# A gated graph update: its weights prepared in the stages ahead, its normalisation moved into the tile loop

## The edit

- The weights of the gated update are loaded in `message_tables`, into space that the sums of the messages take later, and are fused and split in `message_edges` ahead of its loop; the split weights are kept. The clearing of the sums stands behind it.
- The split bias lies in one tile of 35 rows (high parts in rows 0 to 2, low parts in rows 32 to 34, zeros between), and one product adds it where two did.
- The layer norm's mean and scale are kept from `message_tables`, not made again. `prepare` goes from VectorE to ScalarE.
- The result's moments are made in the loop, for four tiles at a time, with a square root on ScalarE; normalising, gamma, the residual and the statistics for the experts follow per tile, six tiles behind. The passes behind the loop and the statistics at the start of `experts` go.

```diff
 def message_tables(k):
+                load_weights(k, sp, update_loaded, [
+                    (w_hh, chunks(t["w_hh_t"])), (w_ih, chunks(t["w_ih_t"])), (w2, chunks(t["w2"])), (b2, t["b2_two"])])
...
             def _(dve):
                 step = Steps(dve, dve_step)
+                nc.vector.memset(bias, 0.0).then_inc(cleared, 1)
 def message_edges(k):
             def _(dve):
                 nc.vector.memset(msg[:, :, :, D:], 1.0).then_inc(prepared, 1)
+                nc.vector.memset(k.bias_two[:].bitcast(F32), 0.0).then_inc(cleared, 1)
+                dve.wait_ge(own_high, 1)
+                nc.vector.tensor_tensor(k.own_l[:], w_hh, k.own_h[:].bitcast(F32), ALU.subtract).then_inc(split, 1)
+                dve.wait_ge(fused, 1)
...
+                dve.wait_ge(split, 2 * KC + 2)
                 nc.vector.memset(acc[:], 0.0).then_inc(prepared, 1)
...
             def _(pe):
-                pe.wait_ge(prepared, 1)
+                for m in range(KC):
+                    for c in range(KC):
+                        nc.tensor.matmul(k.ps[:, 2 * m, :], w2[:, c, bass.ts(m, P)], w_ih[:, c, WIDE_COLS],
+                                         start=c == 0, stop=c == KC - 1)
...
+                pe.wait_ge(split, 2 * KC + 2)
+                pe.wait_ge(prepared, 2)
 def gated_update(k):
             def _(dve):
-                emit_norm(k, dve, st, mv, S["stats_ready"], S["sqrt_ready"], step)
...
-                def prepare(i, o):
-                    nc.vector.tensor_scalar(both[:, o, 0:D], k.xs[:, bass.ts(i, D)], mv[:, 0, bass.ds(i, 1)],
-                                            mv[:, 4, bass.ds(i, 1)], ALU.subtract, ALU.mult)
...
-                    link(4, nc.vector.tensor_tensor(new[:, o, :], new[:, o, :], xn, ALU.add))
-                    link(5, nc.vector.bn_stats(nst[:, o, :], new[:, o, :]))
-                    nc.vector.tensor_scalar(st[:, bass.ts(i, 6)], nst[:, o, :], 1.0, None, ALU.mult)
-                    nc.vector.tensor_scalar(outv[:, bass.ts(i, D)], new[:, o, :], 1.0, None,
-                                            ALU.mult).then_inc(S["finished"], 1)
-                staggered(dve, [(prepare, 0), (low_part, 1), (update, 2)])
-                emit_moments(k, dve, st, mv, S["tile_var"], S["tile_sqrt"], step)
...
+                    link(4, nc.vector.tensor_tensor(y, new[:, o, :], xn, ALU.add))
+                    link(5, nc.vector.bn_stats(st[:, bass.ts(i, 6)], y))
+                    dve.sem_inc(S["finished"], 1)
+                def moments(i, slot):
+                    span = batch(i, slot)
+                    if span is None:
+                        return
...
+                    link(nc.vector.tensor_tensor(dif, s4[:, :, 1], s4[:, :, 4], ALU.subtract))
...
+                    nc.vector.tensor_scalar(eps, var, EPS, None, ALU.add).then_inc(S["tile_var"], 4)
+                def refine(i, slot):
...
+                    dve.wait_ge(S["tile_sqrt"], first + 4)
+                    link(nc.vector.reciprocal(rstd, rstd))
...
+                def finish(i, slot):
+                    y, xsl = outv[:, bass.ts(i, D)], k.xs[:, bass.ts(i, D)]
+                    nc.vector.scalar_tensor_tensor(out=y, in0=y, scalar=mv[:, 0, bass.ds(i, 1)], in1=gamma[:],
+                                                   op0=ALU.subtract, op1=ALU.mult).then_inc(S["centred"], 1)
...
+                    nc.vector.scalar_tensor_tensor(out=xsl, in0=y, scalar=mv[:, 4, bass.ds(i, 1)], in1=xsl,
+                                                   op0=ALU.mult, op1=ALU.add).then_inc(S["whole"], 1)
+                    nc.vector.bn_stats(k.stats[:, bass.ts(i, 6)], xsl).then_inc(S["counted"], 1)
+                staggered(dve, [(low_part, 1), (update, 2), (moments, 2), (refine, 3), (finish, 6)])
             def _(act):
+                def prepare(i, slot):
+                    nc.scalar.activation(both[:, slot, 0:D], k.xs[:, bass.ts(i, D)], ACT.Identity,
+                                         bias=k.mv[:, 2, bass.ds(i, 1)], scale=k.mv[:, 4, bass.ds(i, 1)])
+                    nc.scalar.copy(both[:, slot, 2 * D:2 * D + BIAS_LOW + 1:BIAS_LOW], full[:, bass.ds(i, 1), :].rearrange(
+                        "p i c -> p (i c)"))
+                    nc.scalar.activation(both[:, slot, D:2 * D], k.sums[:, bass.ds(i * W, D)], ACT.Copy,
+                                         scale=inv[:, bass.ds(i, 1)]).then_inc(S["normed"], 1)
+                def root(i, slot):
...
+                    act.wait_ge(S["tile_var"], first + 4)
+                    nc.scalar.activation(mv[:, 4, bass.ds(first, count)], mv[:, 3, bass.ds(first, count)],
+                                         ACT.Sqrt).then_inc(S["tile_sqrt"], 4)
-                staggered(act, [(copy_turned, 0), (gates, 1)])
+                staggered(act, [(prepare, 0), (copy_turned, 1), (root, 3), (gates, 2)])
             def _(pe):
-                        nc.tensor.matmul(out, one, bias_h[:, bias_cols], start=False, stop=False)
-                        return nc.tensor.matmul(out, one, bias_l[:, bias_cols], start=False, stop=True)
+                        return nc.tensor.matmul(out, one, k.bias_two[:, bias_cols], start=False, stop=True)
 def experts(k):
-                emit_norm(k, dve, st, mv, S["stats_ready"], S["sqrt_ready"], step)
+                emit_moments(k, dve, k.stats, mv, S["stats_ready"], S["sqrt_ready"], step)
```

More of the change, by code:

```diff
@@ L1547, in _, with raw_update_weights @@
                     last.then_inc(S["result"], 1)
+BIAS_LOW = 32
+BIAS_ROWS = BIAS_LOW + 3
+def raw_update_weights(k):
+    G = 3 * D
+    flat, at, views = k.sums, 0, []
+    for rows, width in ((P, KC * G), (P, KC * G), (P, KC * D), (P, KC * BIAS_ROWS), (BIAS_ROWS, 4 * D), (BIAS_ROWS, 4 * D)):
+        views.append(flat[0:rows, at:at + width])
+        at += width
+    assert at <= NT * (D + 1)
+    w_hh, w_ih, w2, b2, bias, bias_high = views
+    cut = "p (c n) -> p c n"
+    return (w_hh.rearrange(cut, c=KC), w_ih.rearrange(cut, c=KC), w2.rearrange(cut, c=KC), b2.rearrange(cut, c=KC), bias,
+            bias_high)
 def message_tables(k):
@@ L1555, in message_tables @@
         w, b1 = sb("w", [P, KC, 2 * D]), sb("b1", [P, D])
-        mv = sb("mv", [P, 5, NT])
+        mv = k.mv
+        w_hh, w_ih, w2, b2, bias, _ = raw_update_weights(k)
+        cleared, update_loaded = sem("cleared"), sem("update_loaded")
         xn, xt, out = (sb(n, [P, 4, D]) for n in ("xn", "xt", "out"))
@@ L1568, in _ @@
                                              (w[:, :, D:], chunks(t["w1_t"][D:, :])), (b1[:], across(t["b1"]))])
+                load_weights(k, sp, update_loaded, [
+                    (w_hh, chunks(t["w_hh_t"])), (w_ih, chunks(t["w_ih_t"])), (w2, chunks(t["w2"])), (b2, t["b2_two"])])
+                sp.wait_ge(cleared, 1)
+                for high in (0, BIAS_LOW):
+                    load_weights(k, sp, update_loaded, [
+                        (bias[high + 1:high + 2, 0:3 * D], row(t["b_ih"])),
+                        (bias[high + 2:high + 3, 0:2 * D], row(t["b_hh"][0:2 * D])),
+                        (bias[high + 2:high + 3, 3 * D:], row(t["b_hh"][2 * D:]))])
                 def store(i, o):
@@ L1654, in message_edges @@
         msg = sb("msg", [P, 2, BATCH, W])
+        w_hh, w_ih, w2, b2, bias, bias_high = raw_update_weights(k)
         started = sem("started")
+        fused, own_high, sent_high, bias_whole, bias_kept, cleared, split = (
+            sem(s) for s in ("fused", "own_high", "sent_high", "bias_whole", "bias_kept", "cleared", "split"))
+        WIDE_COLS, REST_COLS = slice(0, 2 * D), slice(2 * D, 3 * D)
         rec_landed = [sem(f"rec_landed{c}") for c in range(BSETS)]
@@ L1690, in _ @@
                 nc.vector.memset(msg[:, :, :, D:], 1.0).then_inc(prepared, 1)
+                nc.vector.memset(k.bias_two[:].bitcast(F32), 0.0).then_inc(cleared, 1)
+                dve.wait_ge(own_high, 1)
+                nc.vector.tensor_tensor(k.own_l[:], w_hh, k.own_h[:].bitcast(F32), ALU.subtract).then_inc(split, 1)
+                dve.wait_ge(fused, 1)
+                nc.vector.tensor_tensor(bias[:, WIDE_COLS], bias[:, WIDE_COLS], k.ps[0:BIAS_ROWS, 4, :],
+                                        ALU.add).then_inc(bias_whole, 1)
+                nc.vector.tensor_tensor(bias[:, REST_COLS], bias[:, REST_COLS], k.ps[0:BIAS_ROWS, 5, 0:D],
+                                        ALU.add).then_inc(bias_whole, 1)
+                for n in range(2 * KC):
+                    cols = REST_COLS if n % 2 else WIDE_COLS
+                    dve.wait_ge(sent_high, n + 1)
+                    nc.vector.tensor_tensor(k.sent_l[:, n // 2, cols], k.ps[:, n, 0:cols.stop - cols.start],
+                                            k.sent_h[:, n // 2, cols].bitcast(F32), ALU.subtract).then_inc(split, 1)
+                dve.wait_ge(bias_kept, 2)
+                nc.vector.tensor_tensor(k.bias_two[BIAS_LOW:BIAS_ROWS, :], bias[BIAS_LOW:BIAS_ROWS, :],
```

(115 more changed lines are left out.)

83 lines of the change are left out of this document (27 added, 56 removed).

## What the kernel has to compute

```python
msgs = jax.nn.silu(h @ W1.T + b1) @ W2.T + b2        # h: the two ends of an edge
agg = jax.ops.segment_sum(msgs, row, num_segments=n_nodes)
agg = agg / (cnt + 1e-08)
gi = agg @ w_ih.T + b_ih                             # 3 x 256 columns
gh = x @ w_hh.T + b_hh                               # x: layer norm of the residual
r = jax.nn.sigmoid(i_r + h_r)
z = jax.nn.sigmoid(i_z + h_z)
n = jnp.tanh(i_n + r * h_n)
x_new = (1.0 - z) * n + z * x
return gamma * (x_new - mu) / jnp.sqrt(var + 1e-05) + beta
...
x = x + _L1_gnn_ref(_layernorm(x, axis=-1), ...)
x = x + _L1_ffn_ref(_layernorm(x, axis=-1)[None], ...)
```

## Baseline

| what | value |
|---|---|
| time, median of 3 runs | 2360.08 us (2358.67 to 2363.47) |
| the profiled execution's own time | 2359.1 us |
| its span | 2357.3 us |
| mean granted TensorE clock | 0.870 |
| TensorE busy | 1825.2 us (77%) |
| VectorE busy | 1659.9 us (70%) |
| ScalarE busy | 611.7 us (26%) |
| GpSimd busy | 1473.0 us (62%) |
| GpSimd's 416 gathers of `message_edges` (line 1683) | 397.0 us busy, 137.4 us idle before them |

### Profiler output for the unedited kernel

The page is one execution under the profiler, slowest core; times in us unless marked ns, Lnnn a source line. Parts: engine busy times, 40 slices in busy tenths (PEclk is TensorE's granted clock), DMA queues, the critical chain, the costliest instruction groups (busy, mean ns, idle before and its releaser), DMA issues. The chain is left out here.

```text
span 2357.3 us, 43513 instructions
## 1 busy us (share of the span) xinstructions
PE 1825.2 (77%) x10673; PEld 1408.1 (60%) x10674; DVE 1659.9 (70%) x3778; ACT 611.7 (26%) x1217; POOL 1473.0 (62%) x1509
## 2 busy tenths in 40 slices
PE   4988842988889886597886888888876996449993
PEld 2447742666666664365645666666664775339993
DVE  6838895888888887875446767777666666686764
ACT  3320000222212221242012333333331221207661
POOL 1777775777777775877766777777772112117771
PEclk8969975888887886798988999999997998569997
DMA  3002203444444445000023444444442000332235
GB/s 113 30 23 96 89 6 98 115 112 112 112 113 112 113 112 90 5 1 1 1 63 87 106 105 105 105 105 106 104 101 51 1 0 0 125 106 81 85 87 188
DMA packets 218696, 186.67 MB, mean 79 GB/s; under 512 B 152955, under 2 KB 182909, under 8 KB 218368
## 3 DMA queue, kind: packets, MB, share of 16 engines
q0 software_dynamic: 58624, 126.32, 19.7%
q1 hardware_dynamic: 156858, 56.29, 9.7%
q10 hardware_dynamic: 3142, 3.20, 0.4%
HBM read 159.96 MB, written 25.70 MB: 79 GB/s over the span
## 5 line engine op out<-in xcount | busy, mean ns | idle before, releaser
L177 POOL DMA_INDIRECT tab_rec_src<-p_pair,p_place x392 | 426.0, 1087 | 137.8 <-issue 114.8
L966 POOL DMA_INDIRECT p_rows<-tab_gat_rows,p_rec x416 | 393.3, 946 | 145.0 <-issue 125.5
L1683 POOL DMA_INDIRECT p_rows<-tab_msg_rows,p_rec x416 | 397.0, 954 | 137.4 <-issue 125.8
L1145 PE MATMUL banks<-p_msg,p_hot 128*128 128x264 f32 x832 | 301.8, 506 | 6.9 <-DVE large L1031 6.9
L1814 PE MATMUL banks<-large,p_hot_t 128*128 x832 | 208.9, 394 | 91.3 <-DVE p_msg L1721 90.4
L1814 PEld LDWEIGHTS banks<-large,p_hot_t 128*128 128x128 f32 x832 | 150.9, 191 | 148.4 <-issue 131.7
L1721 DVE TENSOR_TENSOR p_msg<-banks,p_rows 128x512 f32<-128x512 f32 x208 | 143.0, 689 | 130.6 <-DMA p_rows<-tab_msg_rows,p_rec 127.8
L1145 PEld LDWEIGHTS banks<-p_msg,p_hot 128*128 128x128 f32 x832 | 177.4, 243 | 93.4 <-DVE large L1031 61.1
L1824 PE MATMUL banks<-p_msg,p_hot 128*128 128x257 f32 x832 | 199.4, 382 | 3.1 <-ACT p_msg L1789 3.1
L1031 DVE TENSOR_TENSOR large<-large,banks 128x264 f32 x416 | 177.7, 427 | 29.1 <-DVE large L1031 1.7
L1732 DVE TENSOR_TENSOR large<-large,banks 128x257 f32 x416 | 174.2, 419 | 29.7 <-issue 15.2
(11 more groups left out here) (484 smaller groups left out, 3951.3 us busy)
## 6 DMA issues: line engine op xcount, KB each, us to landing
p_low<-tab_low_rows SPq DMA_DIRECT2D x14, 896.0 KB
p_rec<-tab_rec_gat SPq DMA_DIRECT2D x416, 9.0 KB
p_rows<-tab_gat_rows,p_rec POOLq DMA_INDIRECT x416, 2.8
p_rec<-tab_rec_src SPq DMA_DIRECT2D x416, 1.0 KB
p_rows<-tab_msg_rows,p_rec POOLq DMA_INDIRECT x416, 2.8
tab_rec_src<-p_pair,p_place POOLq DMA_INDIRECT x392
p_w_l<-in_e_w SPq DMA_DIRECT2D x8, 512.0 KB, 7.3
p_w<-in_e_w SPq DMA_DIRECT2D x8, 512.0 KB
```

The lines of the kernel that those rows point to most:

```text
L177: nc.gpsimd.indirect_dma_start(table[0:EP, :], bass.IndirectOffsetOnAxis(ap=place[:, s, j:j + 1], axis=0), pair[:, s, j, :], None).then_in ...
L966: nc.gpsimd.indirect_dma_start(rows[:, s, :], None, t["gat_rows"][:, :], bass.IndirectOffsetOnAxis(ap=rec[:, s, 0:1], axis=0)).then_inc(ro ...
L1145: nc.tensor.matmul(k.ps[:, PRODUCTS + n, 0:W], hot[:, c * BATCH + n, :], msg[:, c, n, :], start=True, stop=True).then_inc(multiplied, 1)
L1683: nc.gpsimd.indirect_dma_start(rows[:, s, :], None, t["msg_rows"][:, :], bass.IndirectOffsetOnAxis(ap=rec[:, s, 0:1], axis=0)).then_inc(ro ...
```

## Forecast, written ahead of the run

The prediction took the gated update as a serial piece of the span on one core, with TensorE pacing its loop. Its terms, 22 - 1 + 6 + 21 + 2 = 50 us saved, gave 2310 us, range 2292 to 2328.

## Measured

Change in run time: -0.82%.

The changed kernel takes 2341.34 us (median of 4 runs, 2340.3 to 2344.78) where the kernel before takes 2359.91 us (4 runs): a ratio of 0.9918, 95% interval 0.9905 to 0.9932. It is 18.6 us faster; 50 us were forecast, and 2341 us lies above the range given. The profiled execution of the changed kernel spans 2339.8 us, 17.5 us less than the 2357.3 us of before.

The account below looks back on a forecast made before the run.

Parts of the forecast that it names:

- the stages ahead: Message stages before the gated update: moved weight work expected hidden beside GpSimd's gathers, with 1 us allowed as cost.
- The loop's term: Gated update's tile loop, 25 tiles: one bias product fewer saves 20 us, VectorE work and table loads leave 6 us.
- The way to be slower that the prediction named: In the loop, table swaps and VectorE's bunches stall every tile over 2 us, eating all 50; about 2370 us; slower 0.03.
- The start of the update: Ahead of the gated update's loop: 27.8 us before the first gate product shrink to about 5.5, 22 us saved.
- the end behind the loop: Between last update and next stage: some 11 us of draining replace 32.6 us, 21 us saved.
- the experts: Start of the expert stage: 8.26 us of statistics vanish, but ScalarE's casts wait for weight loads, so 2 us counted.

## Afterwards

### Why the prediction was right about the way and wrong about the size

**The main cause.** The change moved the normalising of the result from behind the tile loop into it, and what this saved behind the loop it lost inside. With the normalising put back behind the loop, and all the rest of the change kept, the loop from the first to the last sigmoid takes 151.0 us in place of 178.7, the stretch behind it 36.2 us in place of 16.8, and the whole kernel 2333.35 us (0.9883 of the kernel before, 0.9866 to 0.9899) in place of 2341.34 us (0.9918, 0.9905 to 0.9932). So 27.7 us were paid in the loop for 19.4 us behind it. The gain that remains is the weights prepared ahead (23.0 us by the first sigmoid) and the one bias product, less what the stages ahead lost. Between the two profiles 50 us were forecast and 17.5 measured: the loop, which lost 15.2 us where 6 were to be saved, makes 21 of the difference, and the stages ahead, which lost 12.4 where 1 was allowed, make 11.

**How the loop loses them.** The prediction took it that TensorE sets the pace inside the loop. That holds for the undisturbed loop: in the kernel before, and with the normalising put back behind the loop, TensorE is busy for the whole stretch. It does not hold in the changed kernel for up to two tiles in four. There VectorE's queue holds, once in four tiles, eight small chained operations for the moments, and once five for the reciprocal root, ahead of the split, the operation that makes the low parts for TensorE's next products. In one group the eight took 2.34 us, from 1893.24 to 1895.58, and TensorE stood idle for 2.27 us until the split was done. ScalarE's root waits for the same moments and stands in ScalarE's queue ahead of a sigmoid, with a table switch to the root and one back, so that this sigmoid began 3.5 us after its products had ended, and VectorE's next tile began late as well. TensorE's idle time makes 18.4 of the 27.7 us, and it is busy 9.3 us longer. Some 6.8 of these are products at the lower clock: behind four of the stalls (3.09, 2.27, 1.92 and 1.97 us) the granted clock fell from 1.00 to 0.50 (from 2.4 to 1.2 GHz) for some 3 us. The length of a stall alone doesn't tell which: behind one of 1.94 us it stayed at 1.00. Where the other 2.5 us come from is not shown.

**Which of the two matters more.** With the table switches alone taken out (the root made a plain copy) the loop takes 166.0 us, 12.7 less; with 12 of the 13 small operations alone left out, and the switches kept, 156.6 us, 22.1 less. The two add up to more than the whole 27.7 us, as they stand in one chain: moments, root with its switches, sigmoid, next tile. Without the switches the stalls behind the moments are as long as before (1.13, 2.27, 1.95 and 1.97 us against 1.14, 2.27, 1.92 and 1.94); what goes are most of the stalls one tile later (1.3 us in place of 7.6), TensorE's wait ahead of the last sigmoid and two of the four stretches at the lower clock. VectorE's small operations are the larger part: without them TensorE's recorded waits for VectorE's split fall from 15.4 us to 2.5 us though the table is switched as often. The Trainium skill, "ScalarE: Activation LUTs", section "What ACT_TABLE_LOAD costs", gives 1283 ns for a load and, with a drain, 2.66 us for every switch. The trace agrees with the first number (1.28 us) but not with the second: at the switches inside the loop the operation behind a load started within 0.02 us of its end, and two switches with the root between them took 2.81 us, from 1895.72 to 1898.53.

**The loop's term, step by step.** The prediction had one bias product fewer save 0.8 us a tile, 20 us in all, and bunched work and table loads eat 14 of them. This is the step that failed: the mechanism was right, and both sizes were off. The saving was 163.5 - 151.0 = 12.5 us, 0.52 us a tile, measured with the normalising put back behind the loop: the product with the tile of 35 rows is followed by the next one after 0.43 us, where the second of the two products with 3 rows was followed after 0.32 us, so that taking one away saved 0.23 us, and 0.12 at half the width, where the prediction counted the 0.34 and 0.23 us between the two. And the loss was 27.7 us, not 14. The small operations were priced at 0.2 us each, a quarter of them to a tile, and their standing in bunches, which the prediction named, was given no number; chained, they come 0.27 us apart, at only 0.17 us busy, and a whole group stands in one tile's time. That TensorE's clock falls behind a stall was not in the sum at all. The way to be slower that the prediction named, stalls in every tile from table switches and VectorE's bunches, is what happened, with up to 3.1 us, but in one or two tiles of four and not in every one.

**The stages ahead.** The prediction allowed 1 us for them, on the ground that the moved weights would hide beside GpSimd's gathers. Largely they do: the clearing of the sums ends 19.8 us into its phase in place of 6.8, and GpSimd's gathers run on without a gap of more than 0.31 us meanwhile. Yet `gated_update` began 12.4 us later in the first pair of profiles, and 10.6 us later on the mean of four profiles of the changed kernel and its variants against four of the kernel before and its neighbours. Of the 12.4 us, 6.6 were there before the first changed instruction ran, 1.5 came in `message_tables` and 4.3 in `message_edges`. GpSimd's gathers follow one another with gaps of 0.30 us, and other engines wait for them; at the median gathers and scatters were 7 and 9 ns longer in the changed program and in three of its variants (953 to 954 ns for a gather) than in two profiles of the kernel before (946 ns), though their instructions are the same. As an estimate, 832 gathers and 392 scatters make that 832 x 7 + 392 x 9 = 9.4 us, if all of it reaches the span. Moving the statistics tile in SBUF (947 ns) and enlarging an input in HBM (946 ns), each alone on the kernel before, did not bring it about, so the reason stays open. Some of the 6.6 us is spread between executions: in the second profile of the kernel before `message_tables` began 3.2 us later than in the first. The 1.5 us in `message_tables` go with the change itself: with the clearing of the bias and the longer queue of loads its first tile was normalised 7.7 us after the phase's start in place of 4.3.

**What was right.** The start of the update (22 us forecast, 23.0 measured to the first sigmoid), the end behind the loop (21 against 19.6) and the experts (2 against 2.5). In the last, the 8.26 us of statistics were nearly all off the path that ends last: ScalarE's casts of expert weights wait for their loads, the last until 2023.11 us, and TensorE's gate products, which wait for ScalarE, began 18.1 us into the phase in place of 18.5. With the statistics put back there, together with the normalising behind the loop, the phase took only 0.9 us longer, so the 2.5 us can't be put down to them, and the size was met by luck.

### What to carry to other kernels

Work moved from behind a loop into it is only free where the engine that takes it has room within each turn, not on the mean: ask what stands behind it in that engine's queue, and who waits for that. Price a chain of small operations by the distance from one start to the next, not by the busy time. And try to put an operation that needs another function table, and that waits for a slow engine, behind the sigmoid that a loop depends on, not ahead of it; no run here tried that order.

### What the runs showed of the hardware that was not expected

- A stall of 2.27 us on TensorE, in a loop in which it was busy otherwise, was followed by a granted clock of 0.64 from 1898 to 1900 us, 0.50 from 1900 to 1902 us and 1.00 behind that. Stalls of 3.09, 1.92 and 1.97 us were followed by 0.50 too; behind stalls of 1.74 and 1.94 us it stayed at 1.00 (1876 to 1880 and 1958 to 1962 us). The Trainium skill, "TensorE: Matmul & The Clock Gate", section "Part 1: The HAM clock gate", gives 1.2 GHz for the gated state; the trace agrees, with 0.42 us between products in place of 0.23.
- The time that GpSimd takes for an indirect transfer differed between these programs by 7 to 9 ns of some 950, at the shortest and at the median of hundreds, with the same instructions: the shortest gather took 942 ns in four profiles of the kernel before and its neighbours, and 949 ns in four of the changed kernel and its variants.
- At a granted clock of 1.00 and a width of 512 columns, a product with a weight tile of 35 rows was followed by the next one after 0.43 us, one with 3 rows after 0.32 to 0.34 us, and products with full tiles follow each other after 0.23 us.
